# A four-layer graph and expert network on one core: last adjacency span read in column parts, one-hots shared between two engines, one scan of counts, gate stores on two queues, features stored by GpSimd's queue

## The chip, the cores and the metric

The kernel runs on one core of one Trainium2 chip. The metric is the device time of one execution in microseconds (us), as the median of the runs. The program consists of blocks, one after the other; within a block the engines run their own instruction lists and wait for each other by semaphores, and a block ends when every engine has come to its end.

## The reference

`x` holds 3125 nodes of 256 features. Four layers add to it, each on the layer norm of `x`:

```python
x = x + _L0_gnn_ref(_layernorm(x), edge_weight, W1, b1, W2, b2, src, dst)
#   side = segment_sum(vals[:, None] * emb[cols], rows)
#   leaky_relu((emb + side) @ W1 + b1) + leaky_relu(emb * side @ W2 + b2)
x = x + _L0_ffn_ref(_layernorm(x))   # 32 experts, hidden 64, the argmax expert of each node
x = x + _L1_gnn_ref(_layernorm(x), edge_attr_8, ...)   # attention over edges, 8 heads, softmax by dst
x = x + _L1_ffn_ref(_layernorm(x))   # 8 experts, hidden 1024, the two best of each node
```

There are 53125 edges, sorted by `dst`, self loops among them. All data are float32.

## The kernel before, in words

`build_network` (L107) calls the blocks in order. Nodes lie in SBUF as 25 tiles of 125 partitions x 256 (`s.x`, `s.h`).

**gnn0_adjacency (L212).** GpSimd scatters edge weights into a dense table in DRAM, `adj_dram`, in 52 groups of 8 indirect DMAs (L352); rows of the table are 3200 columns apart, 3125 are used. The table is read back in 29 pieces (`PIECES`, L195): 25 of 125 rows ("n", one for each node tile) and 4 of 104 rows ("x", second places of repeated edges). ACT issues the loads (L663 to L674), each piece as two DMAs by rows (0 to 112 and the rest, or 0 to 96 and the rest), after waiting for the scatters that it needs and for a free one of six slots. PE takes the pieces in spans of two (`LEADS`, L216); the one before the last has one piece, the last has the pieces ("n", 24) and ("x", 3), which both need the last group of scatters. For each span PE waits for all its pieces (`piece_in`, L620), then runs over 14 outputs (`COLS`: 2 halves of features x 7 cuts of up to 512 columns, L632), and DVE adds each output from PSUM to `side_t` (L522). SP only writes the zeros of the table at the beginning.

**gnn0_combine (L677).** The dense part of layer one, in 25 tiles.

**moe (L839)** is called as `m0` (32 experts, one choice) and `m1` (8 experts, two choices). Its blocks:

- `gate_scores` (L871). Over 25 tiles with a ring of four slots: DVE normalizes a tile into `h_slot` ("takes", L189), SP stores it to DRAM as two DMAs (rows 0 to 112 and 112 to 125, L901), PE transposes it (L917, with one matmul of `keep_awake`, L868, ahead), ACT copies the transposes out of PSUM (L964), PE multiplies by the gate (L925), DVE adds the bias ("keeps", L945). A take waits until the store of four tiles earlier has landed in both parts (`stored`).
- `choose` (L970). GpSimd fills tables (L1020 to L1038); DVE finds the best experts (L1056 to L1062); PE makes prefix sums over the nodes of a tile and the totals of the tiles, in cuts of 400 columns (L1167, L1168); DVE copies them out (L1083, L1084), sums the totals over the 25 tiles with one scan per expert, of 25 columns at a stride of the number of experts (L1087), and works out each node's place (L1091 to L1110). Then a matmul inverts the places: for each piece of 5 tiles, DVE makes `of_slot` (L1121, 5 instructions), ACT makes one-hots of the low part of the place (`apart`, L1154, 5 instructions; `place_hot`, L1160), and PE multiplies them, 5 fp32 matmuls accumulated in one bank (L1174). There are 5 pieces for m0 and 10 for m1, and two slots each of `of_slot`, `apart` and `place_hot`; `put` counts the pieces that PE has finished. DVE ends with tables of experts and slots (L1128 to L1140).
- the expert tiles (L1180 for m0, L1308 for m1), and the way back: `gather_back` (L1592) for m0, `return_rows` (L1552) for m1.

In **gather_back** GpSimd gathers the results by 25 indirect DMAs (L1629, ring of 8), DVE adds each to `s.x` (L1697), takes its statistics (L153) and builds tables for the attention between them. SP loads the projection weights (L1611) and, after every five tiles, stores five tiles of `s.x` to `x_away` in DRAM (L1615, one DMA of 125 rows x 1280 columns), since the attention uses `s.x` as buffers; the block ends only when all five have landed (L1617). A short block then gives the semaphores back (`recycle`, L89).

**project_qkv (L1721).** Starts with DVE's row scales (L169 to L178) beside GpSimd's memset of `s.acc`, 6600 columns (L1737); then per tile a take (L189), transposes (L1746), products (L1756), copies, and SP stores `kv` (L1810). **attend (L1829)** loops over 232 steps; **project_out** reads `x_away` back (L2226).

Of the kernel before, what the change touches and what calls it, by code (L numbers as in the profile page):

```python
# [27 lines left out]
ds = bass.ds  # L28
# [183 lines left out]
def gnn0_adjacency(nc, t, s):  # L212
# [7 lines left out]
    spans = list(zip(LEADS[:-1], LEADS[1:]))  # L220
    EARLY_ROWS = 18
    HX_GROUP = 12
    AT_LAST, AT_WIDE, AT_RES, AT_BASE, AT_STEP = 34, 40, 46, 52, 58
    with ExitStack() as c:
# [142 lines left out]
        def _(dve):  # L367
# [146 lines left out]
            for i, (lo, hi) in enumerate(spans):  # L514
                for o, (ch, a, b) in enumerate(COLS):
# [10 lines left out]
        def _(pe):  # L526
# [91 lines left out]
            for i, (lo, hi) in enumerate(spans):  # L618
                for j in range(lo, hi):
                    pe.wait_ge(piece_in[j % SLOTS_A], (j // SLOTS_A + 1) * 32)  # L620
                if any(kind == "x" for kind, _ in PIECES[lo:hi]):
                    pe.wait_ge(hx_in, 64)
                for o, (ch, a, b) in enumerate(COLS):
# [13 lines left out]
        def _(act):  # L637
# [23 lines left out]
            of_group = [next(i for i, (lo, hi) in enumerate(spans) if lo <= j < hi) for j in range(len(PIECES))]  # L661

            for j, (kind, n) in enumerate(PIECES):  # L663
# [5 lines left out]
                if j >= SLOTS_A:  # L669
                    act.wait_ge(multiplied, (of_group[j - SLOTS_A] + 1) * OUTS)  # L670
                first, rows = piece_rows(kind, n)
                view = s.adj_dram[first * PITCH:(first + rows) * PITCH, :].rearrange("(p y) o -> p (y o)", p=rows)
                for a, b in split_rows(rows) if rows > 112 else ((0, 96), (96, rows)):
# [197 lines left out]
def gate_scores(nc, t, s, m):  # L871

    EX = m.experts
    with ExitStack() as c:
# [82 lines left out]
        def _(act):  # L957
            row_sqrt(nc, s, act, var_ok, std_ok)
# [8 lines left out]
            stages(act, NT, [(0, copies)])  # L967


def choose(nc, s, m):  # L970
# [3 lines left out]
    with ExitStack() as c:  # L974
# [12 lines left out]
        totals = sb("totals", [P, W])  # L987
# [22 lines left out]
        split_ok, apart_ok, place_ok, slots_ok, put = (sem(nm) for nm in ("sp", "ap", "ph", "sl", "pu"))  # L1010
# [31 lines left out]
        def _(dve):  # L1042
# [38 lines left out]
            dve.wait_ge(ranked, 1)  # L1081
# [1263 lines left out]
```

## Time and profile before

| | |
|---|---|
| median of 3 runs | 2216.39 us (2213.25 to 2216.76) |
| the profiled execution | 2219.59 us |
| its span, first to last instruction | 2217.9 us |
| busy: PE, DVE, POOL, ACT | 1807.9, 1409.0, 1164.2, 957.4 us |
| mean granted clock of TensorE | 0.908 |
| adjacency, last span of PE | 599.7 to 624.6 us |
| gate block and choice of m0 | 689 to 767 us |
| gather_back | 868 to 916 us |
| project_qkv | 917 to 1000 us |
| gate block and choice of m1 | 1693 to 1773 us |

PE is TensorE's matmul, PEld its weight load, DVE VectorE, ACT ScalarE, POOL GpSimd, SP SyncE; "SPq" or "ACTq" before an instruction is the engine's sequencer, for instance issuing a DMA. An fp32 matmul stands as two records. The granted clock is a share of the full 2.4 GHz. Idle time is put down to what released the engine; where that had long been done, it was another, often a DMA.

### The profile page before, as it was taken

The page shows a single profiled execution, that of the slowest core. Times are in us where ns is not written, and L with a number is a line of the kernel's source. Part 1 is how long each engine was busy: PE and PEld are TensorE (multiplying, and loading weights), DVE is VectorE, ACT ScalarE, POOL GpSimd, SP SyncE. Part 2 cuts the span into 40 slices and gives each one's busy share as a digit, 9 for nine tenths or more (in the row PEclk, how much of TensorE's full clock was granted, in tenths as well). Part 3 has the DMA queues.
Part 4 walks back from the last instruction along what each step waited for, and adds up shares of the span by engine and source line. Part 5 has one row for each costly group of instructions (what it writes and reads, how often), then busy time and mean ns, then how long its engine had stood idle before and what let it go on. Part 6 is the DMA issues. An engine that isn't in the chain of part 4 may idle for free. (4 is left out here: it accounts for less than half of the span.)

```text
span 2217.9 us, 39416 instructions
## 1 busy us (share of the span) xinstructions
PE 1807.9 (82%) x9682; PEld 1359.1 (61%) x9694; DVE 1409.0 (64%) x2906; ACT 957.4 (43%) x2786; POOL 1164.2 (52%) x1184
## 2 busy tenths in 40 slices
PE   5199999485697496397999999999979589999991
PEld 3055444132375363155777777777756479999991
DVE  6255333131376554546888888888866578888884
ACT  0200000000012221026777777777732479999980
POOL 5776777777353164307777777777710033333310
PEclk9995999797899598697999999999998689999996
DMA  9994452333302196237777777777722076666646
GB/s 370 402 274 96 109 130 65 85 85 81 80 1 62 30 293 200 93 92 197 203 199 203 200 202 200 199 202 200 200 69 89 15 269 233 221 240 227 225 167 185
DMA packets 161589, 371.00 MB, mean 167 GB/s; under 512 B 65859, under 2 KB 101438, under 8 KB 145994
## 3 DMA queue, kind: packets, MB, share of 16 engines
q0 software_dynamic: 60656, 149.74, 23.6%
q1 hardware_dynamic: 78662, 158.30, 20.9%
q10 hardware_dynamic: 22120, 61.21, 10.5%
q8 instruction: 64, 1.05, 0.2%
q14 instruction: 87, 0.70, 0.1%
HBM read 285.13 MB, written 84.01 MB: 166 GB/s over the span
## 5 line engine op out<-in xcount | busy, mean ns | idle before, releaser
L352 POOL DMA_INDIRECT adj_dram<-ga_row,ga_to x416 | 399.6, 961 | 153.8 <-issue 119.4
L632 PE MATMUL bank<-ga_adj,h 125*128 125x512 f32 (+1 forms) x700 | 290.8, 565 | 85.8 <-issue 85.4
L522 DVE TENSOR_TENSOR sideT<-sideT,bank 128x512 f32<-128x512 f32 (+1 forms) x196 | 119.1, 620 | 268.9 <-PE bank L632 268.9
L632 PEld LDWEIGHTS bank<-ga_adj,h 125*128 125x128 f32 x700 | 130.2, 196 | 237.7 <-issue 237.2
L1935 PE MATMUL bank<-af_wv,af_hot 128*125 128x264 f32 x928 | 255.0, 397 | 21.7 <-issue 15.8
L771 ACT ACTIVATE gc_low<-gc_emb 125x512 f32<-125x512 f32 x25 | 15.8, 630 | 554.7 <-DVE gc_emb L706 554.7
L1421 PE MATMUL bank<-m1e_xT,m1e_w 128*128 128x256 f32 x1536 | 229.6, 286 | 0.3 <-ACT m1e_hid L1467 0.2
L1440 PE MATMUL bank<-m1e_w,m1e_hid 128*128 128x256 f32 x1536 | 224.7, 283 | 0.0
L1901 POOL DMA_INDIRECT x<-kv_dram,step_src x180 | 187.8, 1043 | 54.8 <-issue 54.8
L1901 POOL DMA_INDIRECT h<-kv_dram,step_src x170 | 177.6, 1045 | 51.8 <-issue 51.8
L1421 PEld LDWEIGHTS bank<-m1e_xT,m1e_w 128*128 128x128 f32 x1536 | 203.8, 193 | 0.8 <-ACT m1e_hid L1467 0.4
L1440 PEld LDWEIGHTS bank<-m1e_w,m1e_hid 128*128 128x128 f32 x1536 | 202.2, 192 | 0.0
L1935 PEld LDWEIGHTS bank<-af_wv,af_hot 128*125 128x125 f32 x928 | 158.3, 187 | 64.8 <-issue 39.4
L1369 POOL DMA_INDIRECT m_back_dram<-zero,m_slotplace x64 | 63.7, 996 | 239.0 <-DVE zero L1534 220.1
L1923 PE MATMUL bank<-at_q,af_hotT 125*128 x928 | 172.6, 309 | 9.1 <-DVE af_prod L2103 5.7
L2111 DVE TENSOR_REDUCE af_dots<-af_prod 128x16 f32<-128x512 f32 x232 | 158.9, 685 | 6.0
L2008 ACT ACTIVATE af_away<-col,step_dst 128x125 f32<-128x125 f32 x464 | 159.8, 394 | 2.7 <-PEq L1723 2.7
L1467 ACT ACTIVATE zero<-bank,m1e_w2raw 128x256 f32<-128x256 f32 x256 | 124.9, 488 | 41.5 <-PE bank L1421 23.7
L1943 PE MATMUL bank<-at_acc,ident 125*125 x464 | 141.8, 386 | 0.0
L1517 DVE TENSOR_TENSOR m1e_hid<-zero,m1e_hid 128x256 fp32r<-128x256 f32 x256 | 108.5, 424 | 47.0 <-ACT m1e_hid L1467 46.6
L2036 ACT COPY at_acc<-bank 125x264 f32 x232 | 88.1, 380 | 113.2 <-PE bank L1943 94.7
L1923 PEld LDWEIGHTS bank<-at_q,af_hotT 125*128 125x128 f32 x928 | 129.3, 195 | 12.0 <-issue 11.6
(387 smaller groups left out, 3711.4 us busy)
## 6 DMA issues: line engine op xcount, KB each, us to landing
adj_dram<-zero SPq DMA_DIRECT2D x25, 1562.5 KB, 17.1
ga_adj<-adj_dram ACTq DMA_DIRECT2D x25, 1367.2 KB
m1e_w2raw<-in_m_w SPq DMA_DIRECT2D x32, 1028.0 KB, 7.4
h<-in_m_w SPq DMA_DIRECT2D x32, 1024.0 KB, 5.4
m0e_w<-in_m_w SPq DMA_DIRECT2D x56, 192.5 KB, 3.8
m_back_dram<-m0e_y ACTq DMA_DIRECT2D x56, 128.0 KB, 3.6
adj_dram<-ga_row,ga_to POOLq DMA_INDIRECT x416, 5.8
kv_dram<-pq_kv SPq DMA_DIRECT2D x25, 224.0 KB
```

What stands on the lines that cost most here:

```text
L352: pool.indirect_dma_start(s.adj_dram, bass.IndirectOffsetOnAxis(to[:, b:b + 1], 0), total[:, b:b + 1], None).then_inc(landed[k], 16)
L522: v.tensor_tensor(here, here, bank, ALU.add).then_inc(added, 1)
L632: last = nc.tensor.matmul(s.bank[u % BANKS][:, 0:b - a], stat, adj[0:rows, j % SLOTS_A, a:b], start=(j == lo), stop=(j == hi - 1))
L1421: last = nc.tensor.matmul(ps, w1[wi][:, sl, kc, b // BP, b % BP * 128:(b % BP + 1) * 128], x_t[xi][:, sl, kc, :], start=(kc == 0 and i == ...
L1440: last = nc.tensor.matmul(s.bank[6 + sl][:, i * D:(i + 1) * D], hid_s[hi][:, sl, b, i * 128:(i + 1) * 128], w2[wi][:, sl, b // BP, b % BP ...
L1467: ins = nc.scalar.activation(to, s.bank[2 + b % HBANKS][:, 0:R], ACT.Relu, bias=w2_raw[:, k % SLOTS, W2 - HB + b:W2 - HB + b + 1])
L1901: pool.indirect_dma_start(rows[q % RR][:, g, :], None, s.kv_dram, bass.IndirectOffsetOnAxis(s.step_src[:, q * G + g:q * G + g + 1], 0)).th ...
L1923: last = nc.tensor.matmul(s.bank[2 + q % 2][:, g * D:(g + 1) * D], hot_t[:, q % HT, g * TE:(g + 1) * TE], of_tile[:, part * D:(part + 1) * D],
L1935: nc.tensor.matmul(s.bank[6 + q % 2][0:P, 0:AD], hot[:, q % HR, g, :], wv[:, q % WV, g, :, :].rearrange("p h e -> p (h e)"), start=(g == 0 ...
L1943: nc.tensor.matmul(s.bank[6 + q % 2][0:P, 0:AD], s.ident[0:P, 0:P], s.acc[:, ds(node * AD, AD)], start=False, stop=True).then_inc(summed, 1)
L2008: ins = nc.scalar.activation(away[:, q % 2, g, :], s.col[:, 0:P], ACT.Abs, scale=-1.0, bias=s.step_dst[:, q * G + g:q * G + g + 1])
L2111: v.tensor_reduce(dots[:, j % 2, k:k + G * NH], prod[:, q % 2, :, :].rearrange("p g (h e) -> p (g h) e", h=NH), AX.X, ALU.add).then_inc(re ...
```

## The change

1. The pieces of the last span (`LAST` is the index of its first piece) are read in three column parts, 0 to 1024, 1024 to 2048 and 2048 to 3125, each in two DMAs by rows, on one semaphore per part; ("n", 24) from ACT's queue and ("x", 3) from SP's, which waits for the same scatters and the same free slot. PE and DVE go through the last span's outputs in the order of columns, and PE waits for a part ahead of its first output.
2. In `gate_scores` SP stores rows 112 to 125 of a tile and ACT rows 0 to 112, ahead of its copy of that tile.
3. In `choose` the totals are laid out by expert, and one scan runs over all of them, with a factor that is 0 at the first tile of each expert; GpSimd writes these factors ahead of its other tables. Cuts are 512 columns. Every third piece's one-hots (1, 4, 7) are made by DVE with one comparison after the piece's `of_slot`, the others by ACT as before.
4. `x_away` is stored in `project_qkv` by GpSimd, after its memset; that block waits for it at its end.

```diff
+    LAST = spans[-1][0]
+    PARTS = [(0, 1024), (1024, 2048), (2048, N)]
+    BY_PART = sorted(COLS, key=lambda col: (col[1], col[0]))
...
+        part_in = [sem(f"pi{k}x") for k in range(3)]
...
+        def last_piece(eng, j, kind, n):
+            first, rows = piece_rows(kind, n)
+            view = s.adj_dram[first * PITCH:(first + rows) * PITCH, :].rearrange("(p y) o -> p (y o)", p=rows)
+            for part, (c0, c1) in enumerate(PARTS):
+                for a, b in split_piece(kind, rows):
+                    eng.dma_start(adj[a:b, j % SLOTS_A, c0:c1], view[a:b, c0:c1]).then_inc(part_in[part], 16)
...
+            j, (kind, n) = len(PIECES) - 1, PIECES[-1]
+            sp.wait_ge(scattered, (n + 1) * XR // GB)
+            sp.wait_ge(multiplied, (of_span(j - SLOTS_A) + 1) * OUTS)
+            last_piece(sp, j, kind, n)
...
             for i, (lo, hi) in enumerate(spans):
-                for j in range(lo, hi):
+                for j in range(lo, hi) if lo < LAST else ():
                     pe.wait_ge(piece_in[j % SLOTS_A], (j // SLOTS_A + 1) * 32)
...
-                for o, (ch, a, b) in enumerate(COLS):
+                for o, (ch, a, b) in enumerate(COLS if lo < LAST else BY_PART):
                     u = i * OUTS + o
+                    if lo == LAST and ch == 0 and a in (0, 1024, 2048):
+                        pe.wait_ge(part_in[a // 1024], 64)
...
-            for j, (kind, n) in enumerate(PIECES):
+            for j, (kind, n) in enumerate(PIECES[:-1]):
...
+                if j >= LAST:
+                    last_piece(act, j, kind, n)
+                    continue
...
+        cut = split_rows()[0][1]
...
             def stores(q, k, loop):
                 sp.wait_ge(h_in, done(q, RING))
-                for a, b in split_rows():
-                    sp.dma_start(m.h_dram[ds(q * P + a, b - a), :], h_slot[a:b, k, :]).then_inc(stored[k], 16)
+                sp.dma_start(m.h_dram[ds(q * P + cut, P - cut), :], h_slot[cut:P, k, :]).then_inc(stored[k], 16)
...
+            def stores(q, k, loop):
+                act.wait_ge(h_in, done(q, RING))
+                act.dma_start(m.h_dram[ds(q * P, cut), :], h_slot[0:cut, k, :]).then_inc(stored[k], 16)
...
-            stages(act, NT, [(0, copies)])
+            stages(act, NT, [(0, stores), (0, copies)])
...
-        cuts = [(a, min(a + 400, W)) for a in range(0, W, 400)]
+        cuts = [(a, min(a + 512, W)) for a in range(0, W, 512)]
...
+        on_vector = [i for i in range(len(pieces)) if i % 3 == 1]
...
+            pool.memset(going_on[:, :, :], 1.0).then_inc(flag_ok, 1)
+            pool.wait_ge(flag_ok, 1)
+            pool.memset(going_on[:, :, 0], 0.0).then_inc(flag_ok, 1)
...
+            by_tile = totals[:, :, :].rearrange("p e n -> p n e")
             for i, (a, b) in enumerate(cuts):
                 v.tensor_copy(in_tile[:, a:b], s.bank[i][0:P, 0:b - a])
-                link(v.tensor_copy(totals[:, a:b], s.bank[2 + i][0:P, 0:b - a]))
-            link(v.memset(pos[:, :], 1.0))
-            for e in range(EX):
-                ins = v.tensor_tensor_scan(run[:, e::EX], pos[:, e::EX], totals[:, e::EX], 0.0, ALU.mult, ALU.add)
-            link(ins)
-            counts = run[:, (NT - 1) * EX:NT * EX]
+                v.tensor_copy(by_tile[:, a // EX:b // EX, :], tiles_of(s.bank[2 + i][0:P, 0:b - a]))
+            link(v.memset(pos[:, 0:EX], 1.0))
+            dve.wait_ge(flag_ok, 2)
+            link(v.tensor_tensor_scan(counted[:, :, :].rearrange("p e n -> p (e n)"),
+                                      going_on[:, :, :].rearrange("p e n -> p (e n)"),
+                                      totals[:, :, :].rearrange("p e n -> p (e n)"), 0.0, ALU.mult, ALU.add))
+            counts = counted[:, :, NT - 1]
...
                 ins.then_inc(slots_ok, 1)
+                if i in on_vector:
+                    v.tensor_tensor(place_hot[:, i % SLOTS, :, :], s.col[0:P, 0:128].unsqueeze(1).broadcast_to([P, GN, 128]),
+                                    low[:, k, n0:n0 + GN].to_broadcast([P, GN, 128]), ALU.is_equal).then_inc(own_place_ok, 1)
...
-            for i, (k, n0) in enumerate(pieces):
-                if i >= SLOTS:
-                    act.wait_ge(place_ok, i - SLOTS + 1)
+            on_scalar = [i for i in range(len(pieces)) if i not in on_vector]
+            for at, i in enumerate(on_scalar):
+                k, n0 = pieces[i]
+                if at >= SLOTS:
+                    act.wait_ge(place_ok, at - SLOTS + 1)
...
-            for n in range(0, NT, GT):
-                sp.wait_ge(added, n + GT)
-                sp.dma_start(s.x_away[:, n * D:(n + GT) * D], s.x[:, n * D:(n + GT) * D]).then_inc(x_out, 16)
             sp.wait_ge(w_in, 16)
-            sp.wait_ge(x_out, LN_PIECES * 16)
...
             pool.memset(s.acc[:, :], 0.0).then_inc(cleared, 1)
+            for n in range(0, NT, GT):
+                pool.dma_start(s.x_away[:, n * D:(n + GT) * D], s.x[:, n * D:(n + GT) * D]).then_inc(x_out, 16)
             pool.wait_ge(cleared, 1)
+            pool.wait_ge(x_out, LN_PIECES * 16)
```

## Rows read from the trace of the kernel before

**Rows 1.** timeline of PE, adjacency block: start us, us, engine, line, operation, out<-in, [idle before].

```profile
599.68 2.04 PE L632 MATMUL bank<-ga_adj,h 125*128 125x512 f32 x2 [18.30 <-issue]
...
624.17 0.39 PE L632 MATMUL bank<-ga_adj,ga_hx 104*128 104x53 f32 x2
```

**Rows 2.** busy times by stretch, adjacency block: stretch, its us, engines, clock, DMA share, GB/s.

```profile
583.00:589.00 6.00, 0.00 (x0) 0.00 (x0) 0.00 (x0) 0.00 (x0) 0.00 (x0) 0.72 0.74 160
589.00:595.00 6.00, 0.00 (x0) 0.00 (x0) 0.00 (x0) 0.00 (x0) 0.00 (x0) 0.50 1.01 235
595.00:601.00 6.00, 1.32 (x2) 0.83 (x3) 0.00 (x0) 0.00 (x0) 0.00 (x0) 0.50 0.36 84
```

**Rows 3.** timeline of DVE, gate blocks of m0 and m1: takes (L189).

```profile
694.04 0.41 DVE L189 TENSOR_SCALAR m0g_hs<-x,mean,rstd 125x256 f32 x1
...
716.56 0.41 DVE L189 TENSOR_SCALAR m0g_hs<-x,mean,rstd 125x256 f32<-125x256 f32 x1 [0.83 <-DMA m_h_dram<-m0g_hs]
...
1698.62 0.41 DVE L189 TENSOR_SCALAR m1g_hs<-x,mean,rstd 125x256 f32 x1 [0.31 <-PE bank L917]
```

**Rows 4.** the gate stores by their line: ns min/median/max, first and last start us.

```profile
L901 SPq DMA_DIRECT2D m_h_dram<-m0g_hs x50: 316/317/1193, 691.2 to 720.1; - x50
```

**Rows 5.** timeline of POOL: first instruction of the choice at m0 and at m1.

```profile
722.05 0.92 POOL L1020 IOTA m0c_exno<- 125x800 f32 x1 [35.85 <-SPq L974]
...
1730.94 0.48 POOL L1020 IOTA m1c_exno<- 125x200 f32 x1 [111.31 <-SPq L974]
```

**Rows 6.** busy times by stretch, gate blocks of m0 and m1.

```profile
713.00:717.00 4.00, 3.28 (x24) 2.27 (x24) 1.99 (x8) 1.48 (x4) 0.00 (x0) 1.00 0.41 121
...
1706.00:1708.00 2.00, 2.00 (x11) 1.77 (x10) 0.76 (x4) 0.37 (x1) 0.00 (x0) 0.50 0.32 96
```

**Rows 7.** gather_back: timelines of POOL and DVE, and one stretch.

```profile
871.98 0.96 POOL L1629 DMA_INDIRECT m0b_back<-m_back_dram,m_place  x1 [0.30 <-issue]
...
883.61 0.49 DVE L1697 TENSOR_TENSOR x<-x,m0b_back 125x256 f32<-125x256 f32 x1 [3.62 <-DMA m0b_back<-m_back_dram,m_place]
...
908.67 0.75 DVE L153 BATCH_NORM_STATS2 stats<-x 125x6 f32<-125x256 f32 x2
...
910.00:912.00 2.00, 0.00 (x0) 0.00 (x0) 0.00 (x0) 0.00 (x0) 0.00 (x0) 0.50 0.31 115
```

**Rows 8.** timeline of ACT, expert block of m0: a DMA issue and what follows.

```profile
849.77 0.34 ACTq L1279 DMA_DIRECT2D m_back_dram<-m0e_y  x1
...
850.26 0.36 ACT L1274 ACTIVATE m0e_hid<-bank,m0e_w 64x128 f32<-64x128 f32 x1 [1.28 <-PE bank L1246]
```

**Rows 9.** groups by line: scans (name, xcount | busy us, mean ns | idle).

```profile
L1087 DVE TENSOR_TENSOR_SCAN m0c_run<-m0c_pos,m0c_totals 125x25 f32<-125x25 f32 x32 | 3.8, 221 | 0.0
...
L2150 DVE TENSOR_TENSOR_SCAN af_scar<-af_swall,af_seq 1x272 f32<-1x272 f32 x29 | 20.6, 712 | 7.1 <-ACT af_seq L2047 7.1
```

**Rows 10.** the choice at m0 and m1: timelines of PE and DVE, a group, a stretch.

```profile
754.31 11.30 PE L1174 MATMUL bank<-m0c_ofslot,m0c_placehot 125*128 125x56 f32 x50 [18.22 <-ACT m0c_placehot L1160]
...
1750.92 6.30 PE L1174 MATMUL bank<-m1c_ofslot,m1c_placehot 125*128 125x128 f32 x30 [9.49 <-ACT m1c_placehot L1160]
...
1770.97 1.38 PE L1174 MATMUL bank<-m1c_ofslot,m1c_placehot 125*128 125x128 f32 x10 [0.26 <-ACT m1c_placehot L1160]
...
743.11 0.99 DVE L1091 TENSOR_TENSOR m0c_over<-m0c_run,m0c_steps 125x800 f32<-125x800 f32 x1
...
L1121 DVE SCALAR_TENSOR_TENSOR m1c_ofslot<-col,m1c_high,m1c_vals 125x128 f32<-125x128 f32 x50 | 13.9, 347 | 7.6 <-PE bank L1174 7.6
...
750.00:761.00 11.00, 6.69 (x30) 6.62 (x31) 5.86 (x27) 8.95 (x25) 0.00 (x0) 0.50 0.00 0
```

**Rows 11.** start of project_qkv on POOL and DVE, and POOL's next instruction.

```profile
917.46 5.60 POOL L1737 MEMSET at_acc<- 125x6600 f32 x1 [15.27 <-POOLq L91]
...
917.96 5.13 DVE L172 TENSOR_SCALAR mean<-mean 125x25 f32<-125x25 f32 x1
...
1002.00 0.96 POOL L1901 DMA_INDIRECT af_rows<-kv_dram,step_src  x1 [78.94 <-POOLq L1723]
```

More of the change, by code:

```diff
@@ L283, in gnn0_adjacency, with of_span, split_piece @@
         block = c.enter_context(nc.Block())
+        def of_span(j):
+            return next(i for i, (lo, hi) in enumerate(spans) if lo <= j < hi)
+        def split_piece(kind, rows):
+            return split_rows(rows) if kind == "n" else ((0, 96), (96, rows))
+        def last_piece(eng, j, kind, n):
[4 more added lines that the diff above has]
+                    eng.dma_start(adj[a:b, j % SLOTS_A, c0:c1], view[a:b, c0:c1]).then_inc(part_in[part], 16)
         @block.sync
@@ L669, in _ @@
                 if j >= SLOTS_A:
-                    act.wait_ge(multiplied, (of_group[j - SLOTS_A] + 1) * OUTS)
+                    act.wait_ge(multiplied, (of_span(j - SLOTS_A) + 1) * OUTS)
+                if j >= LAST:
+                    last_piece(act, j, kind, n)
+                    continue
                 first, rows = piece_rows(kind, n)
                 view = s.adj_dram[first * PITCH:(first + rows) * PITCH, :].rearrange("(p y) o -> p (y o)", p=rows)
-                for a, b in split_rows(rows) if rows > 112 else ((0, 96), (96, rows)):
+                for a, b in split_piece(kind, rows):
                     act.dma_start(adj[a:b, j % SLOTS_A, :], view[a:b, 0:N]).then_inc(piece_in[j % SLOTS_A], 16)
@@ L986, in choose @@
         in_tile = sb("intile", [P, W])
-        totals = sb("totals", [P, W])
+        totals = sb("totals", [P, EX, NT])
+        counted = sb("counted", [P, EX, NT])
+        going_on = sb("goingon", [P, EX, NT])
         run = sb("run", [P, W])
@@ L1096, in _ @@
             link(v.tensor_scalar_mul(base[:, :], base[:, :], float(m.rows)))
-            link(v.tensor_tensor(pos[:, :], run[:, :], totals[:, :], ALU.subtract))
+            link(v.tensor_tensor(tiles_of(pos[:, :]), counted[:, :, :].rearrange("p e n -> p n e"), by_tile, ALU.subtract))
             link(v.tensor_tensor(pos[:, :], pos[:, :], in_tile[:, :], ALU.add))
@@ L1149, in _ @@
             act.wait_ge(split_ok, 1)
-            for i, (k, n0) in enumerate(pieces):
-                if i >= SLOTS:
-                    act.wait_ge(place_ok, i - SLOTS + 1)
+            on_scalar = [i for i in range(len(pieces)) if i not in on_vector]
[3 more added lines that the diff above has]
+                    act.wait_ge(place_ok, at - SLOTS + 1)
                 for n in range(GN):
-                    ins = nc.scalar.activation(apart[:, i % SLOTS, n, :], s.col[0:P, :], ACT.Abs,
+                    ins = nc.scalar.activation(apart[:, at % SLOTS, n, :], s.col[0:P, :], ACT.Abs,
                                                bias=low[:, k, n0 + n:n0 + n + 1], scale=-1.0)
                 ins.then_inc(apart_ok, 1)
-                act.wait_ge(apart_ok, i + 1)
+                act.wait_ge(apart_ok, at + 1)
                 if i >= SLOTS:
                     act.wait_ge(put, i - SLOTS + 1)
-                nc.scalar.activation(place_hot[:, i % SLOTS, :, :], apart[:, i % SLOTS, :, :], ACT.Relu, bias=1.0, scale=-1.0
+                nc.scalar.activation(place_hot[:, i % SLOTS, :, :], apart[:, at % SLOTS, :, :], ACT.Relu, bias=1.0, scale=-1.0
                                      ).then_inc(place_ok, 1)
@@ L1170, in _ @@
             for i, (k, n0) in enumerate(pieces):
-                pe.wait_ge(place_ok, i + 1)
+                if i in on_vector:
+                    pe.wait_ge(own_place_ok, on_vector.index(i) + 1)
+                else:
+                    pe.wait_ge(place_ok, i + 1 - sum(o < i for o in on_vector))
                 pe.wait_ge(slots_ok, i + 1)
@@ L1600, in gather_back @@
         stats_ok = c.enter_context(count(nc, f"{m.name}b_stats"))
-        x_out, w_in, lasts_tr, early, tabs_ok = (
-            c.enter_context(count(nc, f"{m.name}b_" + nm)) for nm in ("xo", "wi", "lt", "ea", "tb"))
+        w_in, lasts_tr, early, tabs_ok = (
+            c.enter_context(count(nc, f"{m.name}b_" + nm)) for nm in ("wi", "lt", "ea", "tb"))
         NR = STEPS * G
```

8 lines of the change are left out of this document (4 added, 4 removed).

## The prediction

> **What bounds the kernel now.** I first read the page's busy shares: PE 82%, no other engine above 64%, so no engine bounds the whole; the program is a chain of blocks, each with its own limit. The chain that ended last covers only the final block and says nothing of the ones that change. So I went block by block: where an engine sits idle, on the timeline; then what moved meanwhile, in tables of stretches.
>
> In the adjacency block the last span cannot begin before both its pieces have landed. PE stands idle for 18.3 us, starts at 599.68 and ends 24.9 us later, at 624.56 [rows 1]. Meanwhile the DMA engines read 2.86 MB, nearly all between 584 and 598 [rows 2].
>
> In the gate block of m0, takes 4 to 24 start at 694.04 and 716.56, 1.13 us each [rows 3]. SP issues 50 DMAs for them from 691.2 to 720.1, so 0.58 us each and 1.17 a tile [rows 4]: SP's issuing is the limit. It falls 3 us behind the last take, and the next block starts at 722.05 [rows 5]. PE has slack there (3.28 of 4 us) at a granted clock of 1.00. At m1 the same loop begins alike, but from 1706 the clock is 0.50 (the lower level, 1.2 GHz) and PE is busy for the whole stretch [rows 6]: the limit there is PE, not SP. The m1 block ends without a backlog, at 1730.94 [rows 5].
>
> In gather_back the adds wait for gathers, once for 3.62 us. DVE ends at 909.42, but the next block starts at 917.46, because the last x_away store moves on alone at 115 GB/s until about 915.3 [rows 7].
>
> **The change, part by part** (sum against the profiled execution).
>
> *Last span in parts.* By [rows 2] the six microseconds to 589 move 960 KB (160 GB/s), the six to 595 1.41 MB. Of the two pieces (229 rows of 12.5 KB) the first part is 1024/3125, 938 KB: it has moved by 588.9. The last 0.5 MB end at about 598.1, and PE starts at 599.68, so landing to start costs 1.6 us, and PE can start at 590.5 instead of 599.68. Its 24.9 us already contain a start at the low clock and stay. The second part (1.88 MB by about 592.7, usable at 594.3) and the third (599.7) come before PE asks for them (about 600.6 and 607.5). New end 615.4: **-9.2**. ACT and SP issue six DMAs each instead of ACT four; only the first two of each queue are ahead of PE's start. Nothing is queued behind SP's two new waits. The shorter rows (4 KB runs) and whether a queue finishes part by part are not shown. Bounds: all parts land together, gain 0; the first lands a little faster, -10. I take -9.2, since the gate stores, rows of 1 KB, move at 121 GB/s without being asked for more [rows 6], and 12.5 KB rows at 235 [rows 2].
>
> *Gate stores split.* SP keeps one issue per tile (0.58). ACT gets one ahead of each copy: from a DMA issue to the next ACT instruction is 0.49 us, an activation like the copy 0.36 [rows 8]; with waits I take 1.0 us per tile. Bounds: 0.82, PE's own work per tile (3.28 in 4 us), and 1.13 as now. Behind ACT's wait for h_in stands its copy, for which PE's scores wait; h_in comes before the turns anyway. m0: take 24 starts at 694.04 + 20 = 714.0, and since SP has no backlog the block ends by the scores, 2.45 us later, plus 0.5 to the next block: 717.0 instead of 722.05, **-5.0** (bounds -2.4 and -8.6). m1: from take 4 at 1698.62 to the fall of the clock near 1705 one tile is won in part, after that PE sets 1.5 us a tile: **-0.8**.
>
> *Counts by one scan.* m0 has 32 scans in 3.8 us. One of 272 columns takes 0.71 us, so one of 800 at most 2.1; some of the 0.71 is fixed, I take 1.8. At m1 8 scans in 1.0 us become one of 200 columns, 0.57. The memset of 800 columns shrinks to 32: -0.6. Against that GpSimd now sets 125x800 and one column ahead of its iotas, and DVE's first instruction waits for the last of these. Its memset of 6600 columns took 5.60 us, so 0.8 for 800, with column and gaps +1.05; at m1 +0.5 [rows 9, 11]. Net m0 **-1.5**, m1 **0**. Cuts of 512 and the transposed copies move the same columns: 0, bounds 0 and +1 (strides are not shown here).
>
> *Shared one-hots.* At m0 PE takes 11.30 us for five pieces without a pause, at clock 0.50: it is the bound, not ACT. So taking pieces 1 and 4 from ACT saves nothing, and DVE, whose tail of tables follows, gets an instruction of 640 columns, 0.83 us by 0.99 for 800, after its last of_slot: **+0.8**. At m1 ten pieces go at 2.23 us each (first at 1750.92, last at 1770.97), which is ACT's pace: PE is slow for three (6.30 us) and then needs 1.4 [rows 10]. After: ACT has 7 x 2.23 = 15.6, DVE 10 x 1.4 (13.9 us in all now) + 3 x 0.83 = 16.5, and both wait for PE's first three pieces and for two slots. Stepping through the ten pieces I get PE's last end at 1768.4 against 1772.4: **-4.0**. Bounds: 0 (PE stays at the low clock, 2.3 a piece) and -6.
>
> *x_away to GpSimd's queue.* The adds then wait only for their gathers, issued every 1.26 us; the last issues near 899.8, lands 3 us later, and DVE ends near 904.2 instead of 909.42. Then the block ends, 2.2 us from 915.3 to 917.46 now, put the next start at 906.4 instead of 917.46: **-11.1**. Bounds: gathers no faster, -5.7; -12. In project_qkv the five DMAs stand behind the 5.6 us memset and before nothing: GpSimd has been idle there for 73 us [rows 7, 11]. At the 115 GB/s of now, 3.2 MB take 28 us; kv stores leave most of the queue's engines free. Cost 0 while the cover lasts.
>
> There is a cost at its start: DVE's L172, an instruction of 25 columns, took 5.13 us, up to the end of GpSimd's memset [rows 11]. The issues could hold DVE's first takes likewise, up to 1 us each. I take 0, for the adds beside GpSimd's gathers last 0.4 to 0.5 us; 5 stays in the range. The Trainium skill ("SBUF — State Buffer", section Who interferes with whom) says that of a DVE instruction using the shared ports and a GpSimd one, the first to start keeps them to its end. The trace agrees for the memset; if the issues did it too, the sum would be 5 us smaller, 2191.
>
> Sum: 9.2 + 5.0 + 0.8 + 1.5 - 0.8 + 4.0 + 11.1 = 30.8. The profiled execution took 2219.59 (span 2217.9), 3.2 above the median of the three, 2216.39. So 2188.8 there, and **2186** as a median.
>
> **Rivals.**
> (a) *The clock holds at m1.* A denser gate loop keeps the 1.00 that m0's loop kept. For: m0 at 1.13 a tile did not fall. Against: m1 fell at nearly the same pace. Then take 24 starts at 1698.62 + 20 and the block ends at 1721.6 instead of 1730.94, 8.6 more than I counted: 2177. The Trainium skill ("TensorE: Matmul & The Clock Gate", Part 1) has recent activity release the throttle; by that a denser loop speaks for this rival.
> (b) *The parts land together.* Both queues' DMAs are spread over the same engines; if the first part ends with the last, the 9.2 are lost: 2195.
> (c) *ACT is no faster a queue, and PE stays slow at m1's places.* ACT's copies and issues add up to SP's 1.13, so m0 keeps only the backlog (-2.4), and m1's choice gains nothing: 2186 + 2.6 + 4.0 = 2193. For: every instruction on ACT between two issues is in order.
> (d) *Slower: the cut rows read badly.* A part takes 4 KB out of every 12.8 KB of the DRAM table. The last span then ends T + 1.6 + 7.5 us after 584, with T the time of 2.86 MB. The other parts win 21.6, so it is slower once that end passes 646.2, T over 53 us, under 54 GB/s; at 45 GB/s T is 64 and the time 2227. Against it: 121 GB/s with rows of 1 KB in the gate block [rows 6].
> That an edit does nothing is in (b) and (c).
>
> **Numbers.** My forecast 0.50, (a) 0.28, (b) 0.09, (c) 0.09, (d) 0.04. Range: from (a), with the better bounds of some parts, 2174, to (b) with (c) or the 5 us on DVE, 2199; that leaves out (d) and mixtures of several misses. About 4.4 us (0.2%) is what a measurement of this kernel can tell from no change. Faster by more: all cases but (d) and a few hundredths for a loss I have not seen, 0.93; within 0.03; slower 0.04.
>
> **What would show it.** L632's first matmul of the last span near 590 with an idle time of 8 to 9 us, and no wait inside the span. SP issuing 25 stores instead of 50 and takes 1.0 us apart at m0; the clock at m1's loop decides (a). 18.3 us of idle ahead of PE would be (b). One scan under 2 us in m0's choice, GpSimd's iota a microsecond later in its block. L1174 at m0 still 11.3 us; at m1 done 4 us sooner in its block. No data moving after DVE's last statistics in gather_back, and the memset of acc 2 us behind them; project_qkv as long as before. The prediction is wrong if the memset still starts 8 us after DVE ended, if project_qkv grew, or if the last span waits for its later parts.

## The result, and the profile of the kernel after

The kernel after takes **2176.52 us** (median of four executions, 2172.11 to 2177.59) against 2214.82 for the kernel before (four, 2213.00 to 2216.76): ratio 0.9822, 95% interval 0.9806 to 0.9837. That is 38.3 us, or 1.8%, faster. The forecast was 2186.0 (range 2174 to 2199), so it is 9.5 us better. The profiled execution after took 2177.59 us (span 2175.9) against 2219.59 (2217.9): 42.0 us less.

**The last span of the adjacency**, timeline of TensorE:

```profile
588.54 2.04 PE L656 MATMUL bank<-ga_adj,h 125*128 125x512 f32 x2 [8.97 <-issue]
...
612.69 0.39 PE L656 MATMUL bank<-ga_adj,ga_hx 104*128 104x53 f32 x2
```

and busy times by stretch (columns as in [rows 2]):

```profile
584.00:586.00 2.00, 0.00 (x0) 0.00 (x0) 0.00 (x0) 0.00 (x0) 0.00 (x0) 0.51 1.04 311
...
592.00:594.00 2.00, 2.00 (x4) 0.87 (x3) 0.69 (x1) 0.00 (x0) 0.00 (x0) 0.50 1.02 236
594.00:596.00 2.00, 2.00 (x5) 0.89 (x5) 0.69 (x1) 0.00 (x0) 0.00 (x0) 0.93 0.21 63
```

TensorE idles 9.0 us and not 18.3 [rows 1], and works for 24.5 us without a wait while the other parts still move, until about 594.5. The end comes 11.5 us earlier; about 2 of them were there already, since the span ahead started at 544.41 against 546.46.

**The gate block of m0**, the stores by line (ns min/median/max, first and last start us), timelines of VectorE and GpSimd:

```profile
L926 SPq DMA_DIRECT2D m_h_dram<-m0g_hs x25: 310/311/353, 680.5 to 703.9; - x25
```

```profile
L985 ACTq DMA_DIRECT2D m_h_dram<-m0g_hs x25: 322/359/383, 680.5 to 704.0; - x25
```

```profile
679.87 1.38 DVE L189 TENSOR_SCALAR m0g_hs<-x,mean,rstd 125x256 f32<-125x256 f32 x4 [0.95 <-DMA m0g_bias<-in_m_gate_b]
...
695.42 0.41 DVE L189 TENSOR_SCALAR m0g_hs<-x,mean,rstd 125x256 f32 x1 [0.53 <-PE bank L942]
...
699.34 0.41 DVE L189 TENSOR_SCALAR m0g_hs<-x,mean,rstd 125x256 f32 x1 [0.53 <-PE bank L942]
```

```profile
706.54 0.77 POOL L1054 MEMSET m0c_goingon<- 125x800 f32 x1 [30.83 <-POOLq L899]
707.36 0.16 POOL L1056 MEMSET m0c_goingon<- 125x32 f32 x1
707.43 0.93 POOL L1057 IOTA m0c_exno<- 125x800 f32 x1
...
1693.17 0.26 POOL L1054 MEMSET m1c_goingon<- 125x200 f32 x1 [103.14 <-SPq L1003]
```

In the middle of the loop four takes are 3.92 us apart, 0.98 a tile; from take 4 (684.58) to take 24 (703.33) it is 0.94 against 1.13 [rows 3]. The last store starts with the last tiles and not 3 us behind them [rows 4]. TensorE is busy for 3.70 of 4 us here (692 to 696), 0.91 a tile; a tile's copy and issue on ACT take 0.37 and 0.36 us. So TensorE is the nearer limit now, and ACT is not. **At m1** the clock tells the story (stretches of the kernel after; those of before are [rows 6]):

```profile
1681.00:1685.00 4.00, 3.71 (x31) 2.99 (x32) 2.34 (x9) 1.48 (x4) 0.00 (x0) 1.00 0.44 135
1685.00:1689.00 4.00, 3.75 (x31) 2.99 (x31) 2.34 (x9) 1.57 (x5) 0.00 (x0) 1.00 0.43 130
```

It is at 1.00 (2.4 GHz) from the block's start to its last tile, and the loop has m0's pace to its end.

**The choice at m0 and m1**, timelines of VectorE and TensorE; compare [rows 9, 10]:

```profile
710.02 0.99 DVE L1093 TENSOR_REDUCE m0c_best<-m_scores 125x25 f32<-125x800 f32 x1 [3.96 <-POOL m0c_before L1075]
...
721.83 1.09 DVE L1122 COPY m0c_totals<-bank 125x512 f32<-125x512 f32 x1
...
723.86 1.82 DVE L1126 TENSOR_TENSOR_SCAN m0c_counted<-m0c_goingon,m0c_totals 125x800 f32<-125x800 f32 x1
...
728.47 1.67 DVE L1137 TENSOR_TENSOR m0c_pos<-m0c_counted,m0c_totals 125x800 f32<-125x800 f32 x1
...
750.74 0.22 DVE L1182 SCALAR_TENSOR_TENSOR m_slotnode<-bank,m0c_none 128x56 int32<-128x56 f32 x1
```

```profile
737.61 10.92 PE L1221 MATMUL bank<-m0c_ofslot,m0c_placehot 125*128 125x56 f32 x50 [16.43 <-ACT m0c_placehot L1204]
...
1729.10 1.35 PE L1221 MATMUL bank<-m1c_ofslot,m1c_placehot 125*128 125x128 f32 x10 [0.21 <-DVE m1c_ofslot L1160]
```

One scan of 1.82 us stands for 3.8; the copy and the subtraction with a transposed view cost 1.09 and 1.67 us (0.69 and 0.99 for as many columns in a row). TensorE at m0 is hardly quicker; at m1 its last matmuls end 37.3 us after the block's first instruction (1693.17 to 1730.45), against 41.4 before (1730.94 to 1772.35, [rows 5, 10]).

**gather_back and project_qkv**, timelines of VectorE and GpSimd, and two stretches; compare [rows 7, 11]:

```profile
887.45 0.75 DVE L153 BATCH_NORM_STATS2 stats<-x 125x6 f32<-125x256 f32 x2
...
890.70 5.13 DVE L172 TENSOR_SCALAR mean<-mean 125x25 f32<-125x25 f32 x1
```

```profile
884.32 0.95 POOL L1672 DMA_INDIRECT m0b_back<-m_back_dram,m_place  x1 [0.30 <-issue]
890.20 5.60 POOL L1780 MEMSET at_acc<- 125x6600 f32 x1 [4.92 <-POOLq L91]
895.74 2.89 POOL L1782 DMA_DIRECT2D x_away<-x  x5
```

```profile
888.00:890.00 2.00, 0.00 (x0) 0.00 (x0) 0.20 (x1) 0.00 (x0) 0.00 (x0) 0.50 0.00 0
...
900.00:904.00 4.00, 4.00 (x14) 2.47 (x13) 0.68 (x2) 0.86 (x2) 0.00 (x0) 0.82 1.00 393
```

Nothing moves behind the last statistics, and the next block follows 2.0 us later. In project_qkv the same 3.2 MB move on all engines, at 393 GB/s together with the kv stores, where SP's queue had 115 at a share of 0.31.

### The profile page after: what moved, and what is told of

It is laid out like the page before. It is cut to its first block and busy times, and to the rows that moved or that the text cites. A ratio compares the mean times of both kernels' runs of the same rounds, so it can differ in the third digit from the quotient of the medians.

```text
span 2175.9 us, 39365 instructions
## 1 busy us (share of the span) xinstructions
PE 1795.6 (83%) x9682; PEld 1349.6 (62%) x9694; DVE 1410.8 (65%) x2873; ACT 945.5 (43%) x2756; POOL 1155.7 (53%) x1193
## 5 line engine op out<-in xcount | busy, mean ns | idle before, releaser
L1981 PE MATMUL bank<-af_wv,af_hot 128*125 128x264 f32 x928 | 254.7, 397 | 21.3 <-issue 15.4
L1947 POOL DMA_INDIRECT x<-kv_dram,step_src x180 | 181.4, 1008 | 59.1 <-issue 50.3
L1969 PEld LDWEIGHTS bank<-at_q,af_hotT 125*128 125x128 f32 x928 | 130.0, 197 | 11.1 <-issue 11.0
```

The source lines that it names most:

```text
L1947: pool.indirect_dma_start(rows[q % RR][:, g, :], None, s.kv_dram, bass.IndirectOffsetOnAxis(s.step_src[:, q * G + g:q * G + g + 1], 0)).th ...
L1969: last = nc.tensor.matmul(s.bank[2 + q % 2][:, g * D:(g + 1) * D], hot_t[:, q % HT, g * TE:(g + 1) * TE], of_tile[:, part * D:(part + 1) * D],
L1981: nc.tensor.matmul(s.bank[6 + q % 2][0:P, 0:AD], hot[:, q % HR, g, :], wv[:, q % WV, g, :, :].rearrange("p h e -> p (h e)"), start=(g == 0 ...
```

## The experiments

The stages below, read in each profile in the same way, carry most verdicts (us). *Span*: start of the span ahead of the last to the start of the last. *Gate m0, m1*: first takes to the next block's first instruction on GpSimd. *Back*: first gather of gather_back to project_qkv's first instruction. *qkv*: from there to attend's first gather.

| kernel | span | gate m0 | gate m1 | back | qkv | time |
|---|---|---|---|---|---|---|
| before | 53.2 | 31.4 | 35.1 | 48.0 | 84.5 | 2219.6 |
| before_again | 52.3 | 31.7 | 30.5 | 48.6 | 84.1 | 2215.0 |
| before_third | 52.0 | 30.6 | 30.5 | 48.6 | 84.2 | 2209.9 |
| after | 44.1 | 26.7 | 24.4 | 36.5 | 83.7 | 2177.6 |
| gate_sp | 42.8 | 30.5 | 30.5 | 36.3 | 84.1 | 2190.5 |
| gate_sp_warm | 43.4 | 30.5 | 30.5 | 36.3 | 84.2 | 2183.0 |
| before_gate | 52.7 | 27.7 | 25.5 | 47.9 | 84.4 | 2201.1 |
| whole_span | 52.7 | 26.2 | 24.4 | 36.9 | 84.1 | 2183.3 |
| parts_act | 43.8 | 26.2 | 24.5 | 36.8 | 84.0 | 2177.4 |
| x_sp | 44.0 | 25.5 | 24.4 | 47.3 | 84.9 | 2188.4 |
| x_sp_rows | 44.1 | 25.3 | 25.3 | 41.2 | 84.8 | 2181.3 |
| x_sp_late | 44.1 | 26.7 | 25.5 | 36.5 | 93.9 | 2185.1 |
| memset_late | 43.4 | 27.8 | 24.5 | 36.5 | 85.7 | 2176.1 |
| best_a | 43.3 | 25.7 | 25.6 | 36.4 | 79.3 | 2170.7 |

The time is that of the profiled execution. What lies outside the five stages scatters too: it is 1958.2 us in memset_late and 1966.3 in gate_sp, which have the same code there (the span ahead starts anywhere from 541.5 to 547.4). So one execution's time decides nothing under some 8 us; the stages do. Of x_sp, x_sp_rows, x_sp_late, memset_late, parts_act and the two repeats of the kernel before there is one execution each.

### gate_sp, gate_sp_warm, before_gate: the stores and the clock

gate_sp undoes the split in the kernel after; before_gate puts it alone into the kernel before. The edit of gate_sp (before_gate has the same lines the other way round):

```diff
 # SP
-                sp.dma_start(m.h_dram[ds(q * P + cut, P - cut), :], h_slot[cut:P, k, :]).then_inc(stored[k], 16)
+                for a, b in split_rows():
+                    sp.dma_start(m.h_dram[ds(q * P + a, b - a), :], h_slot[a:b, k, :]).then_inc(stored[k], 16)
 # ACT
-            stages(act, NT, [(0, stores), (0, copies)])
+            stages(act, NT, [(0, copies)])
```

gate_sp_warm adds to gate_sp, in turns of both gate loops:

```diff
-                keep_awake(nc, s, m, 7)
+                keep_awake(nc, s, m, 7, 2)
```

> The kernel after with the gate stores undone (SP alone stores both row ranges of every tile). Theory A (the split store shortens both loops, and at m1 the denser loop is what keeps TensorE's clock): from the first take to the next block 31 us at m0 (26.7 in the profile after) and 35 us at m1 (24.4), granted clock at m1 falls to 0.50 ahead of the last takes, time 2176.5 + 4.7 + 10.6 = 2192 us. Rival B (the fall of the clock at m1 was an accident of the one execution profiled before): m1's loop stays at 1.00 and SP's 1.13 us a tile, 30 us, time 2186 us.

> As gate_sp, with two keep-awake matmuls a tile in place of one in both gate loops. Theory A: TensorE idles less, the clock stays at 1.00 at m1 and SP's issuing sets 1.13 us a tile, so m1 takes 30 us and not 35, m0 31 us as in gate_sp; 2187 us, about 5 less than gate_sp. Rival C (the clock falls for another reason than TensorE's idle time): the clock falls as in gate_sp, each tile then carries one 0.4 us matmul more, 1.9 us a tile, m1 41 us, 2198 us.

> The kernel before with the split gate stores alone. Theory A: m0's loop 26.7 us instead of 31.4 and m1's 24.4 instead of 35.1, the clock at m1 stays at 1.00: 2214.8 - 15.3 = 2199.5 us. Rival D (m1's clock was kept by another part of the change, such as what ran ahead of it): only 4.7 us at m0 and about 1 at m1 are won, 2209 us.

Times: gate_sp 2190.47 us (ratio 0.9892, 0.9875 to 0.9909), gate_sp_warm 2188.94 (0.9887, 0.9871 to 0.9904), before_gate 2200.62 (0.9937, 0.9921 to 0.9954). The total of gate_sp fits Theory A, its profile does not. A stretch of m1's loop in gate_sp, and one in gate_sp_warm:

```profile
1698.00:1702.00 4.00, 3.59 (x28) 2.70 (x28) 1.63 (x7) 1.48 (x4) 0.00 (x0) 1.00 0.39 121
```

```profile
1684.00:1688.00 4.00, 4.00 (x29) 2.48 (x27) 1.64 (x8) 1.11 (x3) 0.00 (x0) 1.00 0.34 104
```

SP alone again sets 30.5 us, and the clock, low at the first takes, rises to 1.00 and stays there: without the denser loop. In gate_sp_warm TensorE has no idle time left and the block takes the same 30.5 us, so SP's issuing is the limit there and the second matmul costs nothing; as gate_sp held its clock too, this run does not separate A from B, only C falls. Theory A's 2199.5 us for before_gate came out (2200.62), although it counts in a fall of the clock that four of five profiles do not have. Rival D falls, as m1 takes 25.5 us in before_gate. By the means of the table the split is worth 4.5 us at m0 (31.0 to 26.4) and 5.6 at m1 (30.5, without the fall, to 24.9), in either kernel. The timed differences are 13.7 (before_gate) and 14.0 us (gate_sp against the kernel after, across two series) where the two loops sum to 10.1; the intervals, nearly 4 us either way, are as wide as the rest, which stays unassigned.

### before_again, before_third: was the clock's fall an accident?

The kernel before, unchanged.

> The kernel before, profiled a second time. The run with the gate stores on SP alone had kept TensorE's clock at m1, against Theory A. Rival B (the fall at m1 in the first profile was an accident of that execution): the clock stays at 1.00, m1 takes about 30.5 us from the first takes to the next block and not 35.1, the mean granted clock is 0.913 or more, time near 2214 us. Theory A' (a loop of 1.13 us a tile lets the clock fall more often than not): it falls again, 35 us, mean clock 0.908, 2217 us or more.

> The kernel before, profiled a third time. Rival B (the fall of TensorE's clock at m1 in the first profile is rare, an accident): clock 1.00 in m1's gate loop, 30.5 us from first takes to the next block, about 2214 us. If it falls again (35 us, 2217 to 2220 us), a fall in this loop is a matter of one execution in two or three, and a share of the gain at m1 is due to the split stores as in Theory A.

A stretch of m1's loop in before_again, and GpSimd's first instruction behind it:

```profile
1704.00:1708.00 4.00, 3.59 (x27) 2.68 (x28) 1.56 (x7) 1.11 (x3) 0.00 (x0) 1.00 0.33 101
```

```profile
1725.45 0.48 POOL L1020 IOTA m1c_exno<- 125x200 f32 x1 [106.30 <-SPq L974]
```

No fall inside the loop in either, 30.5 us each (2215.01 and 2209.93 us). The same goes for four of the five profiles with SP issuing alone (three of the kernel before, gate_sp, gate_sp_warm); in one, the first, it fell, and cost 4.6 us. At m0 it fell in none of the five, and in the nine profiles with the split in neither block. Rival B stands. How rare the fall is stays open: the first profile's mean clock over the whole execution was 0.908, the two others' 0.915 and 0.913, and of 18 further executions of the kernel before, three show 0.908 or 0.909, which may or may not be this. What let it fall stays open too: the TensorE work just ahead was the same (3.41 of 4 us busy from 1700 to 1704 in the first profile, 3.40 in before_again).

The clock at a block's start differs as well. At m1 it is 1.00 from the first take in some profiles and 0.50 for the first microseconds in others. With the split the block takes 24.4 to 24.5 us in the first case and 25.3 to 25.6 in the second (before_gate, x_sp_rows, x_sp_late, best_a); with SP alone it is 30.5 us in both (before_again at 1.00, before_third and gate_sp at 0.50), since SP's issuing covers it.

### whole_span, parts_act: the last span

whole_span loads the two last pieces whole from ACT and computes in the old order; parts_act keeps the parts, but issues all twelve DMAs from ACT:

```diff
 # parts_act; SP's load of the last piece goes
+        def last_pieces(eng):
+            for part in range(3):
+                for j in range(LAST, len(PIECES)):
+                    last_piece(eng, j, *PIECES[j], part)
...
 # ACT
+                if j == len(PIECES) - 1:
+                    last_pieces(act)
                 if j >= LAST:
-                    last_piece(act, j, kind, n)
                     continue
```

> The kernel after with the last span's pieces whole again, loaded from ACT's queue alone. Theory A (the early start is the gain): TensorE idles 18 us ahead of the last span instead of 9.0, the span itself stays 24.5 to 24.9 us, 2176.5 + 9.5 = 2186 us. Rival E (two queues move the two pieces faster than one, and that was most of it): the data of the last span also ends 2 us or more later than in the kernel after. Rival F: the 2 us that the spans ahead ended earlier in the profile after belong to this part too, 2188 us.

> The kernel after with both last pieces in column parts, all twelve DMAs from ACT's queue, part by part. Theory P (the parts' order is what matters, the second queue only halves the issuing): the first part's four issues take 2.3 us instead of 1.2, TensorE's idle time ahead of the last span is 10 to 11 us instead of 9.0 and nothing waits inside the span; about 1 us more, 2177.5. Rival Q (one queue moves the data slower than two): the first part lands 3 us or more later and a wait for the second or third part shows inside the span, 2181 us or more.

whole_span: 2185.24 us (0.9871, 0.9851 to 0.9890), 8.7 above the kernel after; TensorE idles 18.72 us, and its data too has moved by about 594.5. So the parts move no faster than whole pieces (Rival E falls); they are only used sooner. The span ahead starts at 544.34 with whole pieces and 544.41 with parts, so its earlier start does not belong to this part of the change either (Rival F falls). parts_act, issues and the first matmuls, against the issues of the kernel after:

```profile
582.07 5.03 ACTq L306 DMA_DIRECT2D ga_adj<-adj_dram  x12
```

```profile
589.22 2.05 PE L657 MATMUL bank<-ga_adj,h 125*128 125x512 f32 x2 [9.33 <-issue]
```

```profile
581.29 3.62 ACTq L301 DMA_DIRECT2D ga_adj<-adj_dram  x6
```

From the first issue to the first matmul 7.15 us with one queue, 7.25 with two, 15.4 with whole pieces. Theory P holds, even without its loss of 1 us: the second queue brings nothing that can be seen here. The data ends near 595.3, as long behind the first issue as with two queues.

### x_sp, x_sp_rows, x_sp_late: queue, rows or place?

x_sp takes x_away back to SP inside gather_back. The other two:

```diff
 # x_sp_rows, gather_back, SP
-                sp.dma_start(s.x_away[:, n * D:(n + GT) * D], s.x[:, n * D:(n + GT) * D]).then_inc(x_out, 16)
+                for a, b in split_rows():
+                    sp.dma_start(s.x_away[a:b, n * D:(n + GT) * D], s.x[a:b, n * D:(n + GT) * D]).then_inc(x_out, 16)
 # x_sp_late, project_qkv: the loop moves from GpSimd to SP
             for n in range(0, NT, GT):
-                pool.dma_start(...)
+                sp.dma_start(...)
             stages(sp, NT, [(0, stores)])
```

> The kernel after with x_away stored from SP's queue inside gather_back again. Theory G (these stores hold up both the gathers and the block's end): first gather to the memset of acc 48.0 us instead of 36.5, 8 us of them behind DVE's last statistics with one transfer moving at 115 to 120 GB/s; project_qkv as in the kernel before, 84.5 us; time 2176.5 + 11.5 - 0.8 = 2187 to 2188 us. Rival H (the gathers ran freely in the profile after for another reason): only the 6 us of the tail come back, 42.5 us, 2182 us.

> As x_sp, with each store of x_away cut at row 112 like the other stores of 125 rows. Theory I (a store of 125 rows uses 5 of the 16 DMA engines, and that, not the place or the queue, made the tail and slowed the gathers): the share of the DMA engines in the tail rises well above 0.31, the last store moves in 2 to 3 us, the block from first gather to memset takes 38 to 40 us, 2179 us. Rival J (the stores and the gathers contend for the engines however they are spread, the store costs its bytes): adds still wait up to 3.6 us and the block takes 44 to 48 us, 2185 to 2188 us.

> The kernel after with the five stores of x_away in project_qkv but on SP's queue, ahead of the kv stores. Theory K (what GpSimd's queue brings is another spread and another line than SP's): the 3.2 MB move at 115 GB/s on 5 engines for 28 us, the first kv stores queue behind them, their four slots fill, TensorE waits, and project_qkv (memset of acc to attend's first gather) takes 95 to 100 us instead of 83.7; 2190 us. Rival L (the place alone is the gain, kv stores pass beside): 84 us, 2177 us.

x_sp gives the block its 47.3 us back, as Theory G had it; the tail is 8.1 us again, and one of the last adds waits 1.46. Cut rows win half: GpSimd's memset, and the same stretch in x_sp_rows and in x_sp:

```profile
892.54 5.60 POOL L1785 MEMSET at_acc<- 125x6600 f32 x1 [7.97 <-POOLq L91]
```

```profile
880.00:890.00 10.00, 0.00 (x0) 0.00 (x0) 4.70 (x13) 0.00 (x0) 3.65 (x4) 0.50 0.61 194
```

```profile
880.00:890.00 10.00, 0.00 (x0) 0.00 (x0) 5.99 (x17) 0.00 (x0) 3.82 (x4) 0.50 0.47 173
```

The block takes 41.2 us, a little above Theory I's 38 to 40 and below Rival J's 44: the five engines were the larger part of the cost (6.1 of 10.8 us). The last store now moves in 2 to 3 us (276 GB/s at a share of 0.96 from 888 to 889). A tail of 5.05 us remains, since the last store is issued only behind the last adds (887.65) and the block ends 2.9 us after its data. x_sp_late shows what the place alone does. Timelines of TensorE, ACT and SP in project_qkv:

```profile
921.77 3.75 PE L1800 MATMUL bank<-zero,pq_hT 128*125 128x256 f32 x6 [7.63 <-ACT pq_hT L1834]
```

```profile
920.68 0.58 ACT L1840 COPY pq_kv<-bank 125x512 f32<-125x512 f32 x1 [11.46 <-DMA kv_dram<-pq_kv]
```

```profile
886.87 7.27 SPq L1857 DMA_DIRECT2D x_away<-x  x5
```

Back takes 36.5 us, so leaving gather_back wins everything there; but ACT's kv copy waits 11.5 us for a store behind x_away, TensorE stands 7.6 us, and project_qkv takes 93.9 (Theory K said 95 to 100, a little too much). On GpSimd's queue both are avoided.

The Trainium skill ("DMA: Bandwidth & Descriptors", section Why a DMA increments its semaphore by 16 and not by 1) counts a DMA's engines by what divides its rows, 125 giving 5, and has some direct copies of GpSimd's queue on trn2 spread over 16 all the same. The trace agrees in both: share 0.31 [rows 7], and 1.00 at 393 GB/s above.

### memset_late, best_a: GpSimd and VectorE

memset_late exchanges the memset of acc and x_away's issues. best_a:

```diff
 # choice: the two memsets of going_on behind the affine_select; and
-        on_vector = [i for i in range(len(pieces)) if i % 3 == 1]
+        on_vector = [i for i in range(len(pieces)) if i % 3 == 1 and m.top == 2]
 # project_qkv, GpSimd, behind the issues of x_away
-            pool.memset(s.acc[:, :], 0.0).then_inc(cleared, 1)
+            for i in range(10):
+                pool.wait_ge(q_ok, SLOTS + i + 1)
+                pool.memset(s.acc[:, i * NT * AD // 10:(i + 1) * NT * AD // 10], 0.0).then_inc(cleared, 1)
```

> The kernel after with GpSimd's two jobs in project_qkv exchanged: the five issues of x_away first, then the memset of acc. Theory M (DVE's instruction of 25 columns lasted 5.13 us because GpSimd's memset had started before it and held what both need): that instruction takes 0.2 us; the memset starts 3 us after the block and one of DVE's first takes, or the first at_q, lasts about 5 us instead; project_qkv (first instruction on GpSimd to attend's first gather) 80 to 83.7 us. Rival N (it is slow for a reason of its own at the block's start): it still lasts 5 us. Rival O (GpSimd's DMA issues hold DVE as its memset does): it lasts about 2.9 us.

> The kernel after with three edits: the two memsets for the scan behind GpSimd's other work in the choice; all one-hots of m0 on ACT (m1 still shared); in project_qkv x_away's issues first, then the memset of acc in ten pieces, one behind each of the first ten tiles' at_q. Theory: DVE's first instruction in the choice comes 1.0 us (m0) and 0.4 us (m1) earlier in its block; m0's choice loses DVE's 0.8 us of one-hots behind the last of_slot and so 0.75 at its end; DVE's first statistics in project_qkv lose the 5 us, and pieces of 0.6 us fit in DVE's idle 1.5 us a tile. Sum 7.2: 2169 us. Rival: each piece holds DVE's take or at_q, TensorE waits for it, and project_qkv gains 1 to 2 us and not 5: 2173 us.

memset_late, timeline of VectorE, and of GpSimd:

```profile
887.56 0.18 DVE L172 TENSOR_SCALAR mean<-mean 125x25 f32<-125x25 f32 x1
...
889.12 7.54 DVE L189 TENSOR_SCALAR pq_h<-x,mean,rstd 125x256 f32<-125x256 f32 x4 [0.25 <-DVE rstd L178]
```

```profile
887.57 2.69 POOL L1781 DMA_DIRECT2D x_away<-x  x5 [5.48 <-POOLq L91]
890.23 5.64 POOL L1782 MEMSET at_acc<- 125x6600 f32 x1
```

Theory M holds in the main: the small instruction takes 0.18 us beside the issues, and VectorE's four takes, 1.38 us before, last 7.54, to 0.79 us past the memset's end. It is the second of the four that is held; alone it reads:

```profile
889.45 6.57 DVE L189 TENSOR_SCALAR pq_h<-x,mean,rstd 125x256 f32<-125x256 f32 x1
```

The Trainium skill ("SBUF — State Buffer", section Who interferes with whom) has the first of the two to start keep the shared ports to its end. In the kernel after that agrees: the memset starts first, at 890.20, and VectorE's instruction of 890.70 waits for its end. In memset_late the record differs: the held take starts 0.78 us ahead of the memset, would have ended at 889.9, and waits for the memset's end all the same. Whether GpSimd held the ports before its recorded start, or the last issue held the take until then, is not shown. Issues alone hold nothing: the first four takes stand beside them in the kernel after and in best_a too, and last 1.38 and 1.39 us. So O falls, and with it the 5 us that the prediction kept as a risk. The simple exchange wins nothing: the four takes end 9.5 us behind the block's start and not 8.3, and qkv is 85.7 us, 2 more, above what was expected. best_a, VectorE and GpSimd:

```profile
895.87 0.93 DVE L189 TENSOR_SCALAR pq_h<-x,mean,rstd 125x256 f32 x1
897.36 0.42 DVE L1822 TENSOR_SCALAR at_q<-bank 125x256 f32 x1 [0.56 <-PE bank L1804]
```

```profile
896.01 0.65 POOL L1784 MEMSET at_acc<- 125x660 f32 x1 [6.74 <-DVE at_q L1824]
```

Eight of the ten pieces stretch a take from 0.40 to 0.93 us, the two others to 0.47 and 0.53 (here too the take is recorded 0.14 us ahead of the piece that holds it), yet VectorE goes on waiting for TensorE, so nobody pays: qkv 79.3, 4.4 less. In the choice VectorE starts 2.60 us behind GpSimd and not 3.48 at m0 (2.21 and 2.59 at m1), and from the first of_slot to the last table m0 takes 14.9 us, as before the change, and not 15.4. **best_a takes 2168.83 us** (2167.23 to 2171.23), ratio 0.9794 (0.9771 to 0.9817), 7.7 below the kernel after where 7.2 were expected; it is the fastest seen.

## Why the prediction was right, and where not

The direction and six of the seven terms (within 0.6 us) held, and for most of them the mechanism. The size missed: the profiles differ by 42.0 us and not 30.8, and 9.8 of these 11.2 lie in one step. The median came 9.5 us below the forecast; 1.6 of that is the kernel before, whose median is 2214.82 by four executions and was 2216.39 by three.

- *Last span*, -9.2: the stage lost 8.9 us (52.6 to 43.7, mean of all profiles of either kind), whole_span's time 8.7. The working called for a first part landing by size at the old rate, and it did. The rival of parts that land together (b), and the badly read cut rows (d), fall: 311 and 236 GB/s.
- *Gate m0*, -5.0: 4.8 between the profiles, 4.5 by the means. The number is right in part by luck. From take 4 to take 24 the loop won 3.8 us and not 2.5 (0.94 a tile, not ACT's 1.0), and its end 2.3 of 2.5; against that the first takes lost 1.3 (4.7 us to take 4 instead of 3.4), as the clock rose to 1.00 3.1 us behind the first take and not 0.8. The bound of 0.82 a tile was misread: 3.28 in 4 us is TensorE's share, and at 1.13 us a tile that is 0.93 of work, so the better bound of the term was 6.5 and not 8.6. This work, and not ACT, is what the loop now runs close to. TensorE did turn quick at m1's places (1.35 us a piece), so (c) falls in both halves.
- *Gate m1*, -0.8: **here the forecast failed**, by "from take 4 at 1698.62 to the fall of the clock near 1705 one tile is won in part, after that PE sets 1.5 us a tile". The fall was taken from one execution as a property of the loop. In two further profiles of the kernel before it was absent. The loop was SP's there as well, 30.5 us, and the split won 6.0. Between the two first profiles the term is 10.6 where 0.8 was forecast: 6 by the split, 4.6 by the accident. Two signs were at hand: that execution stood 3.2 us above the median, and m0's loop, alike and as dense, had kept its clock.
- *Rival (a)* gave 2177, the time measured, and for the wrong reason in part. Its outcome, the clock at 1.00, came; that a denser loop keeps it is not shown, since gate_sp kept it at the old pace. The Trainium skill ("TensorE: Matmul & The Clock Gate", Part 1) has idleness bring the low clock back. The measurement differs: the kernel before had the same busy time just ahead in two executions (3.41 and 3.40 of 4 us), then a clock of 0.50 in one and 1.00 in the other.
- *One scan*, m0 -1.5, m1 0: 1.2 and 0. The scan gave 2.0 and the memset 0.6 as worked out. The transposed views, costed at 0 with a bound of 1, took 0.8 (0.7 in the subtraction, 0.1 in the copies, whose longer run filled a gap of 0.23), and GpSimd's head cost 0.9. The last 0.3 is a shorter wait for TensorE's sums (5.31 us for 5.60), which is scatter: it is 5.18 to 5.60 in profiles with cuts of 400 and 4.61 to 5.79 with cuts of 512.
- *Shared one-hots*, m0 +0.8, m1 -4.0: +0.5 and -4.2 (24.0 to 19.8 us from the start of the first of_slot to that of the last table; 19.7 to 20.6 in the other profiles with the change).
- *x_away*, -11.1: 11.6 in the profiles (10.8 against x_sp); gathers, tail and block end came as stepped through, and project_qkv did not grow (83.7 against 84.5). GpSimd's idle time there was 78.9 us [rows 11], not 73; nothing hung on it.

The terms now sum to 9.4 + 4.8 + 10.6 + 1.2 - 0.5 + 4.2 + 11.6 = 41.3, where the profiles differ by 42.0 (the first term is 11.5 less the 2.0 by which the span ahead started earlier; with these it is 43.3, and what is over is scatter between the stages). Against executions of the kernel before without the fall it is 4.6 less, 36.7, near the 38.3 between the medians.

## What to carry to other kernels

A busy share is no time per item: multiply it by the item's pace before it becomes a bound. Before a stage's limit enters a forecast, ask whether it belongs to the kernel or to the execution profiled: a clock that falls in one of two like loops, in a run above the median, is worth a second profile. Where an engine waits for a load, let the first columns arrive first and start on them; order matters, a second queue did not. A store of 125 rows from SP's queue crawled on 5 of 16 engines (115 GB/s) and held up what was queued behind it; cut the rows, or give it to GpSimd's queue and to a block in which nothing waits for it.

## What was not expected of the hardware

The granted clock fell to 0.50 in one of five profiles of m1's gate loop paced by SP, and stayed there for the loop's remaining 25 us, with TensorE busy for 23.8 of the 24 us from 1706; in the four others it did not fall before the loop's end. A VectorE instruction that was recorded as starting 0.78 us ahead of a GpSimd memset still waited for the memset's end, 6.57 us for 0.40. And a transposed view costs VectorE dearly in fp32: 1.09 against 0.69 us for a copy of 512 columns, 1.67 against 0.99 for a subtraction of 800.
